# The last attention blocks and the FP8 layer: second halves in idle accumulator banks, values turned by transposing DMAs, one integer instruction for the rounding constant

**Profile.** How to read it: one execution, slowest core, us unless ns; L and a number is a source line. 1 busy time by engine, 2 the same in 40 slices (tenths; PEclk the granted TensorE clock), 3 DMA queues, 4 the chain that set the end, 5 groups by cost and what they waited for, 6 DMA issues and landing times.

```text
span 926.3 us, 19923 instructions
## 1 busy us (share of the span) xinstructions
PE 839.8 (91%) x6542; PEld 756.6 (82%) x6542; DVE 721.0 (78%) x1819; ACT 518.7 (56%) x1446; POOL 365.7 (39%) x420
## 2 busy tenths in 40 slices
PE   6899999999999999999997999999897998999534
PEld 6889999999999998888887999999675766777323
DVE  6688878978878977787765767878744889898996
ACT  4677566656756755445433444445454566676356
POOL 3134324323333333666460310241654757442241
PEclk9899999999999999999998999999878999999859
DMA  9899990000100002333224533543311221100008
GB/s 308 291 314 318 320 307 5 0 0 0 34 0 0 2 1 83 111 114 131 87 80 122 149 119 120 156 143 103 109 40 52 70 69 53 64 24 24 1 0 182
DMA packets 52640, 95.11 MB, mean 103 GB/s; under 512 B 5477, under 2 KB 26394, under 8 KB 52561
## 3 DMA queue, kind: packets, MB, share of 16 engines
q1 hardware_dynamic: 45105, 72.87, 25.1%
q0 software_dynamic: 7456, 21.22, 8.1%
HBM read 34.56 MB, written 59.51 MB: 102 GB/s over the span
## 4 chain that ended last, share of the span: by engine, by line
PE 26%; DVE 19%; issue 5%; ACT 3%; another core or an unknown queue 3%; POOL 3%; DVEq 1%; DMA 1%; SPq 0%; ACTq 0%; POOLq 0%
PE py L1231 8%; PE tr L1224 2%; PE proj L2064 2%; DVE x_res L2347 1%; PE score L2115 1%; DVE x_res L2419 1%; DVE y L2397 1%; PE py L1167 1%; PE acc L2132 1%; DVE qn L2793 1%; DVE hid L1467 1%; PE pg L1167 1%; PE acc L1249 1%; DVE xf_max L2459 1%
## 5 line engine op out<-in xcount | busy, mean ns | idle before, releaser
L535 POOL TENSOR_TENSOR prob<-prob,row_inv 128x462 f32<-128x462 f32 (+1 forms) x96 | 83.9, 876 | 181.8 <-DVE row_inv L711 181.8
L898 PE MATMUL acc<-u,probT 128*128 128x256 f32 (+1 forms) x960 | 134.1, 289 | 1.0 <-DVE u L723 1.0
L595 ACT ACTIVATE prob<-score,neg_max 128x77 f32<-128x77 f32 x512 | 121.3, 352 | 15.1 <-DVE neg_max L705 14.7
L851 PE MATMUL score<-m,xnT 128*128 128x462 f32 (+1 forms) x576 | 124.7, 355 | 0.0
L898 PEld LDWEIGHTS acc<-u,probT 128*128 128x128 f32 (+1 forms) x960 | 119.4, 189 | 1.9 <-DVE u L723 1.4
L851 PEld LDWEIGHTS score<-m,xnT 128*128 128x128 f32 x576 | 98.1, 192 | 6.1
L1231 PE MATMUL py<-w1T,hidT 128*128 x426 | 94.1, 357 | 0.0
L585 ACT ACTIVATE probT<-tr 128x512 fp32r<-128x512 f32 (+1 forms) x96 | 52.0, 545 | 66.1 <-PE tr L837 65.7
L1676 POOL DMA_INDIRECT dispatched<-xn,slots x64 | 67.8, 1060 | 51.8 <-DVEq L1460 34.5
L1231 PEld LDWEIGHTS py<-w1T,hidT 128*128 128x128 f32 x426 | 72.9, 194 | 0.0
L700 DVE TENSOR_TENSOR probT<-tr,probT 128x512 fp32r<-128x512 f32 (+1 forms) x96 | 56.5, 592 | 12.9 <-ACT probT L585 12.5
(11 more groups left out here) (381 smaller groups left out, 2080.4 us busy)
## 6 DMA issues: line engine op xcount, KB each, us to landing
dispatched<-zeros SPq DMA_DIRECT2D x1, 33664.0 KB, 113.8
xn<-dispatched SPq DMA_DIRECT2D x71, 128.0 KB, 2.0
dispatched<-hid SPq DMA_DIRECT2D x71, 128.0 KB, 2.1
out<-x_res SPq DMA_DIRECT2D x7, 512.0 KB
x_res<-in_x SPq DMA_DIRECT2D x1, 3072.0 KB, 16.8
consts<-in_L_ffn_W SPq DMA_DIRECT2D x8, 384.0 KB
out<-prob POOLq DMA_DIRECT2D x4, 512.0 KB, 5.5
consts<-in_L_ffn_Ws SPq DMA_DIRECT2D x3, 384.0 KB
```

Of the source, the lines that this page charges most:

```text
L535: gp.tensor_tensor(pr, pr, row_inv[t % 2][:, heads(k)].unsqueeze(2).to_broadcast([P, BANK_HEADS[k], KEYS]), ALU.mult).then_inc(prob_ready, 1)
L595: last = act.activation(prob[t % 2][:, h * KEYS:(h + 1) * KEYS], score_of(t, k)[:, n * KEYS:(n + 1) * KEYS], ACT.Exp, bias=neg_max[t % 2][ ...
L851: last = pe.matmul(score_of(t, k)[:, 0:BANK_HEADS[k] * KEYS], xnT[blk][i][:, dc, j * P:(j + 1) * P], m[w][:, dc, cols(k)], start=(n == 0 a ...
L898: last = pe.matmul(acc[t % 2][:, 0:D], probT[t % 2][i][0:rows, c, :], u[k][0:rows, c, :], start=(c == 0 and q == 0), stop=(c == KCH - 1 an ...
```

**Starting point.**

| what | value |
|---|---|
| median of 3 runs | 928.75 us (926.99 to 974.24) |
| profiled execution: time, span | 928.6 us, 926.3 us |
| busy over the span: PE, DVE, ACT, POOL | 839.8, 721.0, 518.7, 365.7 us |
| 800 to 850 us (attention blocks): PE, DVE, ACT busy | 47.52, 44.61, 34.81 of 50 us |
| 885 to 927 us (last layer): PE, DVE, ACT busy | 18.06, 33.31, 25.81 of 42 us |
| granted PE clock in these two stretches | 1.00, 0.74 of full speed |
| DMA share in these two stretches | 0.06, 0.47 |

**Computes.**

```python
x = x + L0_attention(layernorm(x), ctx)
x = x + L0_experts(layernorm(x))                 # top 2 of 8, and shared ones
# L1 attention: 16 heads of 16, 77 keys
Qp = query @ Wq + bq
Q, K = l2norm(Qp), l2norm(key @ Wk + bk)
out = softmax(Q K^T * SCALE) @ V
y = out @ Wo + bo + Qp
x = x + layernorm(y) * ln_gamma + ln_beta
# L1 feed-forward, x2d = layernorm(x)
scale = min(448 / max(amax(|x2d|), 1e-12), 448)
x_fp8 = clip(x2d * scale, -448, 448).astype(float8_e4m3fn)
acc = x_fp8.astype(f32) @ w_fp8.astype(f32).T
x = x + (acc * (x_scale * w_scale) + bias).astype(bfloat16)
```

**Patch.** In the attention blocks the second half of a query projection goes to `acc[3]` and that of an output projection to `acc[1]`, with waits that keep them apart from the attention's use of these accumulators; some of DVE's pieces change places. In the last layer SP issues transposing DMAs from the rounded values to the turned ones, and PE's transposes and ACT's copies are gone. ACT scales x by a further 2^-121, one DVE instruction makes the rounding constant of it by an AND and an OR of bits, and the next multiplies x by its scale and adds the constant. Values are an eighth of what they were, and `dequant` and the constant row of the bias make up for it.

```diff
+SHIFT = 2.0 ** -3
+LOWEST = 2.0 ** -121
+ROUND_BITS = 0x48400000
+LIMIT_STEPS = 7
...
         e = [flat(tile) for tile in (qp[0], qp[1], qres[0])]
         half16 = lambda tile, m: flat(tile)[:, m * TB:(m + 1) * TB].bitcast(BF16)
         q16, z = [half16(qn, m) for m in range(2)], [tile[:, :].bitcast(BF16) for tile in prob] + [half16(tile, m) for tile in (xnT, oT) for m in range(2)]
-        q16T = [flat(unit[m]).bitcast(BF16).rearrange("p (j c r) -> p j c r", c=DC, r=P) for m in range(2)]
-        tr16 = [acc[m][:, :].bitcast(BF16).rearrange("p (j c r) -> p j c r", c=DC, r=P) for m in range(2)]
+        q16T = [flat(unit[m]).bitcast(BF16).rearrange("p (k r) -> p k r", r=P) for m in range(2)]
         ffn_acc, small = [score[0], score[1], acc[2], acc[3]], tr
-        ffn_names = ("bias_in", "small_mm", "limit_done", "v_ready", "e_ready", "t_done", "q_ready",
-                     "tr_mm", "qT_out", "mm", "z_out", "x_out", "z_added", "stored", "ident_out", "rows_set", "part_step")
+        ffn_names = ("bias_in", "small_mm", "limit_done", "v_ready", "c_ready", "t_done", "q_ready",
+                     "turned_even", "turned_odd", "turned_last", "mm", "z_out", "x_out", "z_added", "stored", "rows_set", "part_step")
         fs = {n: ctx.enter_context(nc.semaphore(n + "4")) for n in ffn_names}
+        q_turned = lambda n, a: (fs["turned_last"], 16) if n == LAST and a else (fs["turned_odd" if n % 2 else "turned_even"], 16 * (n // 2 + 1))
         gathered = g["gathered"]
         two_tiles = lambda ap: ap[:, :].unsqueeze(1).to_broadcast([P, 2, D])
         four_tiles = lambda ap: ap[:, :].unsqueeze(1).to_broadcast([P, TJ, D])
...
 
         def query_bank(n, a):
 
-            return tr if n == 0 and a else proj
+            if a == 0:
+                return proj
+            return acc[3] if n else tr
 
         def value_bank(m):
 
         def pe_queries(pe, n, a):
             if n == 0 and a == 0:
                 pe.wait_ge(s["wq_out"], 1)
-            if n:
-                pe.wait_ge(s["proj_out"], proj_count(n, 0, a) - 1)
             if a == 0:
                 pe.wait_ge(s["xT_out"], DC * (n + 1))
+            elif n >= 2:
+                pe.wait_ge(s["unit_ready"], 2 * DC * (n - 1))
             for b in range(2):
                 j = 2 * a + b
                 for dc in range(DC):
 
         def out_bank(n, a):
 
-            return tr if n == LAST and a else proj
+            if a == 0:
+                return proj
+            return acc[1] if n < LAST else tr
 
         def pe_outputs(pe, n, a):
-            if n < LAST or a == 0:
-                pe.wait_ge(s["proj_out"], proj_count(n, 1, a) - 1)
+            if a == 0:
+                pe.wait_ge(s["proj_out"], proj_count(n + 2, 0, 0) if n + 2 <= LAST else proj_count(n - 1, 1, 0))
+            elif n < LAST:
+                pe.wait_ge(s["unit_ready"], 2 * (DC * (n + 1) + 1))
             if n == 0 and a == 0:
                 pe.wait_ge(s["wo_in"], 16)
             if n == LAST:
             first, end = c % C3 == 0, c % C3 == C3 - 1
             if n and first:
                 pe.wait_ge(s["oT_ready"], DC * (n - 1) + f + 1)
+            if first and f == 0 and n >= 2:
+                pe.wait_ge(s["proj_out"], proj_count(n - 2, 1, 1))
+            if first and f == 1 and n < LAST:
+                pe.wait_ge(s["proj_out"], proj_count(n + 1, 0, 1))
             values = vz[0:rows, b, f, at:at + len(hs), :].rearrange("k h d -> k (h d)")
             for j in range(TJ):
                 col = j % 2 * D
...
             if prv3:
                 dve_last_shift(dve, n - 3)
             dve_units(dve, n - 1, 1)
-            if nxt2:
-                dve_combine(dve, n + 2, 0)
             if nxt:
                 dve_queries(dve, n + 1, 0)
             if nxt2:
+                dve_combine(dve, n + 2, 0)
                 dve_combine(dve, n + 2, 1)
+            if nxt:
+                dve_queries(dve, n + 1, 1)
             dve_query_residual(dve, n)
             if not nxt:
                 dve_beta(dve, LAST - 1)
                 dve_beta(dve, LAST)
-            if nxt:
-                dve_queries(dve, n + 1, 1)
             if nxt2:
                 dve_stats(dve, n + 2)
             dve_units(dve, n, 0)
+            dve_residual(dve, n - 1, 0)
             if nxt2:
                 dve_shift(dve, n + 2)
-            dve_residual(dve, n - 1, 0)
             dve_y_stats(dve, n - 1, 0)
             dve_gamma(dve, n - 1, 0)
+            if nxt:
+                dve_split_q(dve, n + 1, 0)
             if prv2:
                 dve_last_stats(dve, n - 2)
-            if nxt:
-                dve_split_q(dve, n + 1, 0)
             dve_residual(dve, n - 1, 1)
             dve_y_stats(dve, n - 1, 1)
             dve_gamma(dve, n - 1, 1)
...
                 for n in range(ADDED):
                     sp.wait_ge(s["x_done"], n + 1)
                     sp.dma_start(out_blocks[:, n, :, :], g["x"][:, n, :, :]).then_inc(fs["stored"], 16)
+                turn = lambda n, a, ks: sp.dma_start_transpose(q16T[n % 2][:, ks, :], q16[n % 2][:, ks.start * P:ks.stop * P]).then_inc(q_turned(n, a)[0], 16)
+                for n in range(LAST):
+                    sp.wait_ge(fs["q_ready"], n + 1)
+                    if n >= 2:
+                        sp.wait_ge(fs["mm"], 2 * n - 2)
+                    turn(n, 0, slice(0, DC * TJ))
+                sp.wait_ge(fs["mm"], 2 * LAST - 2)
+                for a in range(2):
+                    sp.wait_ge(fs["q_ready"], LAST + 1 + a)
+                    turn(LAST, a, slice(a * TJ, (a + 1) * TJ))
                 sp.wait_ge(fs["part_step"], BIAS_STEPS + 1)
                 for i, (n, js) in enumerate(LAST_PARTS):
                     sp.wait_ge(fs["x_out"], i + 1)
...
                 for n in (LAST - 2, LAST - 1, LAST):
                     for a in range(2):
                         act_last_norm(act, n, a)
-                act.activation(ident16[:, :], g["ident"][:, :], ACT.Copy).then_inc(fs["ident_out"], 1)
 
                 def scaled(n):
                     if n >= V_BUFS:
                         act.wait_ge(fs["q_ready"], n - V_BUFS + 1)
-                    act.activation(v[n % V_BUFS], g["xf"](n).rearrange("p j d -> p (j d)"), ACT.Copy, scale=scales[:, 0:1]).then_inc(fs["v_ready"], 1)
-
-                def copy_qT(n):
-                    act.wait_ge(fs["tr_mm"], n + 1)
-                    if n >= 2:
-                        act.wait_ge(fs["mm"], 2 * n - 2)
-                    act.activation(q16T[n % 2], tr16[n % 2], ACT.Copy).then_inc(fs["qT_out"], 1)
-
-                def copy_last(a):
-                    js = slice(2 * a, 2 * a + 2)
-                    act.wait_ge(fs["tr_mm"], LAST + 1 + a)
-                    if a == 0:
-                        act.wait_ge(fs["mm"], 2 * LAST - 2)
-                    act.activation(q16T[LAST % 2][:, js, :, :], tr16[(LAST + a) % 2][:, js, :, :], ACT.Copy).then_inc(fs["qT_out"], 1)
+                    act.activation(v[n % V_BUFS], g["xf"](n).rearrange("p j d -> p (j d)"), ACT.Copy, scale=scales[:, 2:3]).then_inc(fs["v_ready"], 1)
 
                 def finish(n, a):
                     act.wait_ge(fs["mm"], 2 * n + a + 1)
                 act.wait_ge(fs["limit_done"], 3)
                 for n in range(V_BUFS):
                     scaled(n)
-                act.wait_ge(fs["limit_done"], 5)
-                for n in range(LAST):
-                    copy_qT(n)
-                    if n:
-                        for a in range(2):
-                            finish(n - 1, a)
-                    if n + 4 < NBLK:
-                        scaled(n + 4)
-                for a in range(2):
-                    finish(LAST - 1, a)
-                    copy_last(a)
-                for a in range(2):
-                    finish(LAST, a)
+                act.wait_ge(fs["limit_done"], LIMIT_STEPS)
+                for n in range(NBLK):
+                    if n + V_BUFS < NBLK:
+                        scaled(n + V_BUFS)
+                    for a in range(2):
+                        finish(n, a)
 
             @block.vector
             def _(dve):
...
                 dve.wait_ge(fs["limit_done"], 1)
                 dve.reciprocal(limit[:, 0:1], limit[:, 0:1]).then_inc(fs["limit_done"], 1)
                 dve.wait_ge(fs["limit_done"], 2)
-                dve.tensor_scalar(scales[:, 0:1], limit[:, 0:1], FP8_MAX, FP8_MAX, ALU.mult, ALU.min).then_inc(fs["limit_done"], 1)
-                dve.wait_ge(fs["limit_done"], 3)
+                for col, power in ((2, LOWEST), (0, 1.0), (3, 1.0 / SHIFT)):
+                    dve.tensor_scalar(scales[:, col:col + 1], limit[:, 0:1], FP8_MAX * power, FP8_MAX * power, ALU.mult, ALU.min).then_inc(fs["limit_done"], 1)
+                dve.wait_ge(fs["limit_done"], 4)
                 dve.reciprocal(scales[:, 1:2], scales[:, 0:1]).then_inc(fs["limit_done"], 1)
-                dve.wait_ge(fs["limit_done"], 4)
```

(79 more changed lines are left out.)

**After the run.** The kernel needs nearly the same time, 0.35% more.

The changed kernel takes 930.52 us (median of 42 runs), the one before 927.49 us (42 runs): a ratio of 1.0035, 95% interval 1.0018 to 1.0053, so some 3 us slower. In each kernel one run of the 42 was far longer (974.24 us before, 1074.61 us after, there at a granted clock of 0.73), and the ratio leaves these out. The profiled execution took 931.57 us, with a span of 929.6 us.

A forecast was written before the change was run, and what follows sets the result against it. The prediction took PE to bound the attention blocks and DVE the last layer: 928.75 less 3 us in each gave about 923 us, put at 924 for contention with the accumulating transfers, range 916 to 932.

The forecast's parts named there:

- The attention blocks, 3 us of gain for the second halves in idle accumulators: Attention blocks, about 650 to 875 us: PE is the limit; removing bank waits gains 3 us, part returning as other waits.
- 4.6 us of waits for the emptied bank: Attention blocks: PE idle 4.6 us in all while second query halves wait for DVE to empty the shared bank.
- The rounding, three passes of DVE in place of four: Last layer, where DVE sets the pace: one integer instruction for two takes 0.60 us off, 3.47 to 2.87 us a block.
- the 4.8 us forecast over eight blocks: Last layer: the gain from DVE's shorter rounding, summed over eight blocks, before the turn's cost.
- The turn, 1 to 2 us back at the end and otherwise free: Last half block: DMA turn 2.0 us for 128 KB against about 1.5, plus traffic; some 1 to 2 us lost.
- an allowance for traffic beside it: Last layer: contention with the accumulating transfers, which moved the forecast from about 923 to 924 us.
- the 4.2 us that the two buffers were said to bear: Last layer: a turn may take 4.2 us without stall; buffers return every 5.7 us, products take 1.5.
- The prediction's other side: Last layer: 256 KB turns take 8 us beside 5.5 us accumulating transfers; a block takes 4.75 us, the kernel about 934.
- the forecast net gain of 3 us: Last layer: 4.8 us gained by the rounding, less some 1 to 2 us for the turn at the end.
- ScalarE, said not to bind once its copies were gone: Last layer: ScalarE loses its copies and does not set the pace; no size given.

**Why the prediction was wrong.**

A turn is here the transposing DMA that carries one block's rounded values to their turned place, and the last layer is the time from its first instruction, DVE's reduction to `x_amax`, to the end of the span. The forecast was 924 us, 5 us faster, in a range of 916 to 932. The kernel got 3 us slower (ratio 1.0035, interval 1.0018 to 1.0053). The median, 930.52 us, lies in the range, but the direction is wrong.

**The main cause** is the transposing DMAs of the last layer running beside the DMAs that accumulate z into the output. With both, a turn of a block (256 KB) took up to 9.6 us from issue to landing and the last layer 50.3 us, against 42.2 us before. With the values turned by PE and ScalarE again it took 39.9 us, and the kernel 916.43 us, a ratio of 0.9917 to the kernel before. With the accumulating DMAs left out, the turns took 3.1 us in the median and the layer 40.8 us, 9.5 us less, while the same omission saved only 1.7 us in the kernel before. So 7.8 us arise only where both kinds of DMA run. With the accumulating DMAs made plain stores of the same bytes it took 42.8 us. Why these two kinds of DMA hold each other up is not shown.

**The attention blocks, 3 us of gain for the second halves in idle accumulators: right in direction, rather low.** With this part alone the kernel was 5.8 us faster (2.8 to 8.8). Five attention blocks, measured from the store of one block to that of the block five later, took 116.3 to 117.1 us in the five traces with it and 118.6 to 120.8 us in the three without, 3.3 us between the means. That the total is above this may be the remaining blocks, but no trace shows it: the attention as a whole, from its first transpose to the last layer, took 226.4 to 229.6 us with the new code and 225.6 to 230.9 us with the old. The mechanism was in part as told. PE, which the forecast called the limit, stood idle 6.0 to 7.0 us in those five blocks with the new code and 8.9 to 9.4 us with the old. But the forecast gave the gain to 4.6 us of waits for the emptied bank, of which its own row gave only 4.0 us to DVE's emptying. These waits went, and about as much idle time appeared before the same products (5.5 us in place of 4.6; over all traces 3.0 to 5.6 with the new code, 4.1 to 7.0 with the old), now for the transposed x and for `unit`, with which DVE empties the accumulator that the second halves use. What in the new order made a block shorter was not isolated.

**The rounding, three passes of DVE in place of four, 0.60 us less a block, 2.87 in place of 3.47 us: mis-sized.** The fused multiply and add took 1.28 us where the plain add took 1.21, and a block took 3.11 us in steady state, 0.36 us less. With the turns on PE, ScalarE was busy without a gap from 897 to 903 us, so it bound there too. In place of the 4.8 us forecast over eight blocks the whole layer gained 2.3 us, measured with the turns back on PE.

**The turn, 1 to 2 us back at the end and otherwise free: the step that failed.** It rested on the landing time of a plain 128 KB transfer, 2.0 us, and on an allowance for traffic beside it, in the end 1 us of the sum, that no row supported. Alone the turn of 256 KB kept to that scale: 3.1 to 3.2 us. Half a block took 2.4 us without accumulating DMAs, and the end of the layer was then 2.4 us longer than in the kernel before, likewise without them, so that part was a little low. But beside the turns of the fourth and the fifth block up to three accumulating DMAs were in flight. These two turns landed after 9.5 and 9.6 us, far over the 4.2 us that the two buffers were said to bear. Even that figure was too high: it counted 1.5 us for a block's products, and at a granted clock of 0.50 they ran from 907.05 to 909.81 us, 2.8 us. Two blocks of 3.11 us less 2.8 us leave an estimated 3.4 us. DVE stood still for 7.4 us. And each later turn waited for products which waited for the turn two blocks earlier, so that the last rounding came at 914.86 us and the last turn landed at 924.16 us. The prediction's other side, a turn of 8 us beside accumulating transfers and 934 us, had this mechanism; it was given too little weight. In place of the forecast net gain of 3 us the layer lost 8.1 us, of which 7.8 us are the two kinds of DMA together.

**ScalarE, said not to bind once its copies were gone: right.** It was busy 19.5 us of the layer's 50.3, and most of its waits were for PE.

**The sum.** The last layer as changed with the old attention was 8.2 us slower (ratio 1.0089), the new attention with the old layer 5.8 us faster. Together 2.4 us slower, and 3.2 us (0.35%) were measured. Two parts with opposite signs hid each other. That the median stayed inside the range was luck: with the attention's gain at the forecast 3 us in place of 5.8 it would by this estimate have been about 933 us.

**What to carry to other kernels.**

Before work moves from an engine that has time left to the DMA queues, price it beside the traffic of that very stretch: here a DMA share of 0.47, nearly all from accumulating DMAs, was enough to make a turn of 3.1 us one of 9.6 us. When a producer's buffer is freed by a DMA's landing, the longest landing counts and not the median, since two buffers bore only about one block of delay here (an estimated 3.4 us, at 3.11 us a block). When a change has parts in two stages, split each trace at an instruction that both kernels share, and time each part alone.

**What the runs showed of the hardware.**

- An accumulating DMA took more packet time on the DMA engines than a plain store of as many bytes, and mixed badly with transposing ones. In the last layer of the changed kernel the packets took 40.8 x 0.34 = 13.9 us of all 16 engines without any of the six, 42.8 x 0.59 = 25.3 us with six plain stores and 50.3 x 0.70 = 35.2 us with six accumulating DMAs. So one took 1.9 us plain and 3.5 us accumulating, here beside turns. In the kernel before, without turns (42.2 x 0.47 = 19.8 us, and 40.5 x 0.07 = 2.8 us without them), it was 2.8 us. The rise from 2.8 to 3.5 us is an estimate of the interference; in which kind of packet it lies is not shown. The page of the profile counts 34.56 MB read from HBM in each of these runs, accumulating or not, so it does not show what the longer time is spent on.
- The transposing DMAs moved small packets, all under 512 bytes: the whole program has 61,120 - 52,640 = 8,480 packets and 97.21 - 95.11 = 2.10 MB more than before, 248 bytes a packet. Alone they came to a share of 0.46 at 87 GB/s, which makes an estimated 190 GB/s at a share of 1. The six plain stores, 3.15 MB in 25.3 - 13.9 = 11.4 us, come to 276 GB/s by the same working. The Trainium skill, page "Advanced Engine Details and Errata", section "X-Bar Transpose (TRN2)", expects 350 to 400 GB/s and calls such DMAs as fast as regular ones; the estimates here are below both, and the measurement decides for turns of this size, though no run here kept the engines full with turns alone.
- An issue of a transposing DMA occupied the SyncE queue for 1.19 to 1.39 us in the changed kernel (once 2.41 us with the old attention), where a store's took 0.33 us.
- Without the transposes PE's mean granted clock in the layer was 0.50 of full speed in place of 0.74, the lower of its two levels (1.2 of 2.4 GHz) throughout, and a product of 128x256 took 421 ns in the median where it had taken 272 ns. From 888 to 891 us the clock was 0.50 in both kernels. In the one before, PE was busy 3.00 of 3 us from 897 to 900 us and 2.79 from 900 to 903, and the clock was 0.78 in the latter stretch and 1.00 after it. In the changed one PE was busy 8.22 of 9 us from 891 to 900 us, then not at all until 906 us, and the clock stayed at 0.50. Where the turns were quick the low clock cost the layer little: without the accumulating DMAs it took 40.8 us at 0.54, the kernel before 40.5 us at 0.75.
- The program's parts that no edit touched vary by several us between executions: the first transpose of the second attention began at 645.0 to 656.2 us in the eight traces, so a difference of 3 us between two spans says nothing by itself.
